# Linear attention on one core: quads of denominators, mixing in 32x32 tiles, longer rings of pieces

**Trace summary.** The page is one execution under the profiler, slowest core; times in us unless marked ns, Lnnn a source line. Parts: engine busy times, 40 slices in busy tenths (PEclk is TensorE's granted clock), DMA queues, the critical chain, the costliest instruction groups (busy, mean ns, idle before and its releaser), DMA issues. The chain is left out here.

```text
span 5330.8 us, 97583 instructions
## 1 busy us (share of the span) xinstructions
PE 5102.7 (96%) x31976; PEld 2498.0 (47%) x31976; DVE 3992.7 (75%) x5122; ACT 2791.8 (52%) x5168; POOL 3101.9 (58%) x1336
## 2 busy tenths in 40 slices
PE   6989999999999999999999999999978999999887
PEld 3434444444444444444444444444436655555333
DVE  3228888888888888888888888888835887677533
ACT  1114666666666666666666666666651334433401
POOL 0005888888888888888888888888850000000000
PEclk9997999999999999999999999999979999999998
DMA  3230010010100000000101010011121000000254
GB/s 152 94 116 20 11 28 23 13 26 12 28 23 16 24 20 19 26 14 23 28 11 28 11 26 25 13 26 43 41 96 54 12 31 22 31 22 25 81 160 158
DMA packets 97275, 217.89 MB, mean 41 GB/s; under 512 B 12848, under 2 KB 22192, under 8 KB 93616
## 3 DMA queue, kind: packets, MB, share of 16 engines
q1 hardware_dynamic: 96816, 211.85, 12.5%
HBM read 131.07 MB, written 80.22 MB: 40 GB/s over the span
## 5 line engine op out<-in xcount | busy, mean ns | idle before, releaser
L703 DVE TENSOR_REDUCE b_mx<-b_pmax 128x1 f32<-128x512 f32 x4096 | 2518.6, 682 | 499.6 <-PE b_pmax L533 495.1
L669 ACT ACTIVATE b_prob<-b_pscore 128x512 f32<-128x512 f32 x4096 | 2183.7, 609 | 1233.4 <-PE b_pscore L548 1225.0
L514 POOL TENSOR_TENSOR b_sums<-b_sums,b_prob 128x1024 f32<-128x1024 f32 x1024 | 2444.7, 2387 | 441.4 <-DVE b_sums L722 306.4
L533 PE MATMUL b_pmax<-b_kst,b_qst 96*128 96x512 f32 x4096 | 1849.3, 455 | 35.4 <-DMA b_qst<-scratch_ql 15.0
L548 PE MATMUL b_pscore<-b_qst,b_kst 98*128 98x512 f32 x4096 | 1644.6, 402 | 19.5 <-ACT b_prob L669 9.7
L533 PEld LDWEIGHTS b_pmax<-b_kst,b_qst 96*128 96x128 f32 x4096 | 776.5, 190 | 1088.2 <-DVE b_mx L703 740.0
L561 PE MATMUL b_pout<-b_prob,b_vst 128*32 128x512 f32 x8192 | 994.0, 603 | 0.0
L508 POOL TENSOR_TENSOR b_sums<-b_prob 128x1024 f32<-128x1024 f32 x256 | 607.9, 2375 | 453.2 <-ACT b_prob L669 448.3
L548 PEld LDWEIGHTS b_pscore<-b_qst,b_kst 98*128 98x128 f32 x4096 | 778.4, 190 | 144.1 <-ACT b_prob L669 56.1
L1337 DVE SCALAR_TENSOR_TENSOR d_dsum<-d_ypad,d_dw,d_dsum 128x2048 f32<-128x2048 f32 x288 | 681.7, 2367 | 10.2
L722 DVE TENSOR_TENSOR b_sums<-b_prob 128x1024 f32<-128x1024 f32 x256 | 475.6, 1858 | 49.0 <-ACT b_prob L669 49.0
(11 more groups left out here) (129 smaller groups left out, 2314.4 us busy)
## 6 DMA issues: line engine op xcount, KB each, us to landing
b_kst<-scratch_kh SPq DMA_DIRECT2D x32, 512.0 KB, 9.3
b_qst<-scratch_qh SPq DMA_DIRECT2D x128, 128.0 KB, 2.5
scratch_att<-b_outn SPq DMA_DIRECT2D x128, 128.0 KB
scratch_num<-d_num SPq DMA_DIRECT2D x64, 256.0 KB, 2.0
f_num<-scratch_num SPq DMA_DIRECT2D x8, 2048.0 KB, 10.1
f_rden<-scratch_rden SPq DMA_DIRECT2D x64, 256.0 KB, 9.4
a_x<-in_x SPq DMA_DIRECT2D x4, 2048.0 KB, 14.5
scratch_qh<-a_high SPq DMA_DIRECT2D x8, 1024.0 KB, 4.0
```

The lines of the kernel that those rows point to most:

```text
L514: pool.tensor_tensor(acc, acc, p[:, step, :], ALU.add).then_inc(pool_added, 1)
L533: pe.matmul(pmax[max_bank(place_of(u, m))][:], qst[0:SUMS, b, t * P:(t + 1) * P], kst[0:SUMS, par, j * BANK:(j + 1) * BANK], start=True, s ...
L669: act.activation(prob[:, kt % PBUF, half * BANK:(half + 1) * BANK], pscore[score_bank(hs)][:], ACT.Exp, scale=SCALE).then_inc(exped, 1)
L703: dve.tensor_reduce(mx[:, b, t, j:j + 1], pmax[max_bank(place_of(u, m))][:], AX.X, ALU.max).then_inc(max_read, 1)
```

**Starting point.**

| | before |
|---|---|
| median of three runs | 5332.25 us (5329.99 to 5335.01) |
| the profiled execution | 5332.55 us, span 5330.8 us |
| TensorE busy, 4200 to 4300 us | 99.66 of 100 us |
| VectorE busy, 4200 to 4300 us | 84.95 of 100 us |
| ScalarE busy, 4200 to 4300 us | 34.46 of 100 us |
| TensorE busy, 5040 to 5100 us | 24.59 of 60 us |

**Task.**

```python
qkv = jnp.einsum('oc,bchw->bohw', w_qkv, x)                     # 1536 channels, 64x64 pixels
qkv_ms = jnp.concatenate([qkv, _aggreg(qkv, w_dw, w_pw)], 1)    # 5x5 depthwise, then 8x8 mixing
# heads of 8 channels; q and k through relu
v1 = jnp.concatenate([v, jnp.ones_like(v[:, :, :1])], axis=2)
vk = jnp.einsum('bhdn,bhen->bhde', v1, k)
out = jnp.einsum('bhde,bhen->bhdn', vk, q)
out = out[:, :, :-1] / (out[:, :, -1:] + EPS_ATT)
out = jnp.einsum('oc,bchw->bohw', w_proj, out)                  # then batch norm and residual
```

**Modification.** Denominators: the product for one piece (128x16 weights) is replaced by one for every fourth piece, in which four products with 128x32 weights fill the four 32-partition blocks of one bank; VectorE inverts the quad in the linear stage, and the inverses of 16 heads are stored to DRAM. The project stage no longer loads, inverts and stores denominators. Mixing: the four 128x128 products of a tile become sixteen 32x32 ones at one place, and each mixed piece is read by four activations in place of one. The rings of pieces hold six in place of four, and the queries' products run two steps behind in place of three.

```diff
-    LAG = {K: 1, V: 1, Q: 3}
-    RING = 4
+    LAG = {K: 1, V: 1, Q: 2}
+    RING = 6
+    QUAD = 4
...
-            def mix(i):
-                T, n = i // CHUNKS, chunk_of("x", i)
-                if n == 0:
-                    pe.wait_ge(dlink, (T + 1) * TAPN)
-                    pe.wait_ge(x_read, T * CHUNKS + SUPER)
-                pe.matmul(pdw[n][:], bd[:, T % 2, :], dsum[:, T % 2, n * BANK:(n + 1) * BANK],
-                          start=True, stop=True).then_inc(l_done, 1)
+            def mix(T):
+                b = T % 2
+                pe.wait_ge(dlink, (T + 1) * TAPN)
+                pe.wait_ge(x_read, T * CHUNKS + SUPER)
+                for r in range(4):
+                    rows = slice(r * BLK, (r + 1) * BLK)
+                    for c in range(ALONE):
+                        mm = pe.matmul(pdw[r][c * BLK:(c + 1) * BLK, :], bdq[rows, b, :],
+                                       dsum[rows, b, c * BANK:(c + 1) * BANK], start=True, stop=True)
+                mm.then_inc(l_done, 1)
...
-                    free(number[kind, i, "den"])
-                    pe.matmul(ppost[1][0:HPG, :], den_w[:, at, :], mine, start=True, stop=True).then_inc(post_done, 1)
+                    if i % QUAD == QUAD - 1:
+                        free(number[kind, i, "den"])
+                        for c in range(QUAD):
+                            mm = pe.matmul(ppost[1][c * BLK:(c + 1) * BLK, :], den_w[:, at, :],
+                                           piece[kind][:, (i - QUAD + 1 + c) % RING, :], start=True, stop=True)
+                        mm.then_inc(post_done, 1)
...
-                if 0 <= x < LAST and x % CHUNKS >= SUPER:
-                    mix(x)
+                if 0 <= x < LAST and x % CHUNKS == SUPER:
+                    mix(x // CHUNKS)
...
-            def read_mix(i):
-                T, n = i // CHUNKS, chunk_of("x", i)
-                act.wait_ge(l_done, T * ALONE + n + 1)
-                act.activation(slot("x", i), pdw[n][:], func(i)).then_inc(x_read, 1)
...
                 if 0 <= x < LAST and x % CHUNKS >= SUPER:
-                    read_mix(x)
+                    read_conv5(x)
...
+            def invert(kind, i):
+                dve.wait_ge(post_read, number[kind, i, "den"] + 1)
+                at = den[:, quad_number[kind, i] % 2, :]
+                dve.reciprocal(at, at).then_inc(inverted, 1)
             for T in range(TILES):
                 b = T % 2
+                for p in quads_before[T]:
+                    invert(*p)
...
+            def store_quad(kind, i):
+                q, at = quad_number[kind, i], part_of(kind)
+                row = (at * GROUPS + group_of(i)) * HPG
+                sp.wait_ge(inverted, q + 1)
+                for c in range(QUAD):
+                    n = chunk_of(kind, i - QUAD + 1 + c)
+                    sp.dma_start(scr.rden[row:row + HPG, n * BANK:(n + 1) * BANK],
+                                 den[c * BLK:c * BLK + HPG, q % 2, :]).then_inc(den_stored[q % 2], 16)
...
# stage_project, SyncE and VectorE
-            for s, at in zip(den_in, (slice(0, BANK), slice(BANK, N))):
-                sp.dma_start(dens[:, 0, at], scr.den.rearrange("a g h n -> (a g h) n")[:, at]).then_inc(s, 16)
...
-                    sp.wait_ge(inv_out[b], 16 * (i + 1))
...
-            invert(0)
-            invert(1)
             divide(0, 0)
             for n in range(CHUNKS):
-                if n + 2 < CHUNKS:
-                    invert(n + 2)
```

More of the change, by code:

```diff
@@ L48, in __init__ @@
         self.num = nc.dram_tensor("scratch_num", (2, GROUPS, P, N), F32, kind="Internal").ap()
-        self.den = nc.dram_tensor("scratch_den", (2, GROUPS, HPG, N), F32, kind="Internal").ap()
         self.rden = nc.dram_tensor("scratch_rden", (2 * GROUPS * HPG, N), F32, kind="Internal").ap()
@@ L984, in stage_linear @@
             for i in posts_at[s][kind]:
-                parts = (("num", 0), ("den", 1)) if role_of(i) == Q else (("tr", 1 if kind == "x" else 0),)
+                if role_of(i) != Q:
+                    parts = (("tr", 1 if kind == "x" else 0),)
+                elif i % QUAD == QUAD - 1:
+                    parts = (("num", 0), ("den", 1))
+                else:
+                    parts = (("num", 0),)
                 for what, bank in parts:
@@ L990, in stage_linear, with inverted_before @@
                     latest[bank] = n
-    final = {(kind, i): number[kind, i, "den" if role_of(i) == Q else "tr"] for kind, i in PIECES}
+    final = {(kind, i): number[kind, i // QUAD * QUAD + QUAD - 1, "den"] if role_of(i) == Q
+             else number[kind, i, "tr"] for kind, i in PIECES}
     v_order = [p for s in range(STEPS) for p in times_at[s]]
     v_number = {p: n for n, p in enumerate(v_order)}
-    q_order = sorted((p for p in PIECES if role_of(p[1]) == Q), key=lambda p: number[(*p, "den")])
+    q_order = sorted((p for p in PIECES if role_of(p[1]) == Q), key=lambda p: number[(*p, "num")])
     q_number = {p: n for n, p in enumerate(q_order)}
+    quads = [p for p in q_order if p[1] % QUAD == QUAD - 1]
+    quad_number = {p: n for n, p in enumerate(quads)}
+    def inverted_before(kind, i):
+        return min(main_step(kind, i) // CHUNKS + 1, TILES)
+    quads_before = {T: [p for p in quads if inverted_before(*p) == T] for T in range(TILES + 1)}
+    quads_after = {T * CHUNKS + ALONE: quads_before[T] for T in range(TILES)}
+    quads_after[TILES * CHUNKS + ALONE] = [p for p in quads_before[TILES] if p[0] == "c"]
+    quads_after[STEPS] = [p for p in quads_before[TILES] if p[0] == "x"]
     def group_of(i):
@@ L1015, in stage_linear @@
         pw = sb("d_pw", [P, 2, P])
-        bd = sb("d_bd", [P, 2, P])
         bdq = sb("d_bdq", [P, 2, BLK])
@@ L1025, in stage_linear @@
         num_w = sb("d_num_w", [P, 2, P])
-        den_w = sb("d_den_w", [P, 2, HPG])
+        den_w = sb("d_den_w", [P, 2, BLK])
         num = sb("d_num", [P, OUT_RING, BANK])
-        den = sb("d_den", [HPG, OUT_RING, BANK])
+        den = sb("d_den", [P, 2, BANK])
         mask = sb("d_mask", [P, P])
@@ L1053, in stage_linear @@
         stored = [sem(f"d_stored{i}") for i in range(OUT_RING)]
+        den_stored = [sem(f"d_den_stored{i}") for i in range(2)]
+        inverted = sem("d_inverted")
         block = ctx.enter_context(nc.Block())
@@ L1076, in store @@
                 r = q % OUT_RING
-                sp.wait_ge(post_read, number[kind, i, "den"] + 1)
+                sp.wait_ge(post_read, number[kind, i, "num"] + 1)
                 sp.dma_start(scr.num[at, group_of(i), :, n * BANK:(n + 1) * BANK],
                              num[:, r, :]).then_inc(stored[r], 16)
-                sp.dma_start(scr.den[at, group_of(i), :, n * BANK:(n + 1) * BANK],
-                             den[:, r, :]).then_inc(stored[r], 16)
+            def store_quad(kind, i):
[6 more added lines that the diff above has]
+                                 den[c * BLK:c * BLK + HPG, q % 2, :]).then_inc(den_stored[q % 2], 16)
             load(0)
@@ L1088, in _ @@
                     load(T + 1)
+                for p in quads_after.get(s, ()):
+                    store_quad(*p)
                 for kind in "xc":
@@ L1092, in _ @@
                             store(kind, i)
+            for p in quads_after[STEPS]:
+                store_quad(*p)
             for r in range(OUT_RING):
-                sp.wait_ge(stored[r], len(range(r, len(q_order), OUT_RING)) * 32)
+                sp.wait_ge(stored[r], len(range(r, len(q_order), OUT_RING)) * 16)
+            for r in range(2):
+                sp.wait_ge(den_stored[r], len(range(r, len(quads), 2)) * 16 * QUAD)
         @block.gpsimd
@@ L1103, in build @@
                 if T >= 2:
-                    pool.wait_ge(l_done, (T - 1) * ALONE)
+                    pool.wait_ge(l_done, T - 1)
                     pool.wait_ge(burst_done, T - 1)
-                pool.tensor_tensor(bd[:, b, :], pw[:, b, :], mask[:], ALU.mult)
                 pool.tensor_tensor(bdq[:, b, :], pw[:, b, 0:BLK], maskq[:], ALU.mult).then_inc(bd_made, 1)
@@ L1120, in blocks @@
                 pool.tensor_tensor(num_w[:, at, :], vks[:, 0:P], mask[:], ALU.mult)
-                pool.tensor_scalar(den_w[:, at, :], hmask[:], vks[:, P:P + 1], None,
+                pool.tensor_scalar(den_w[:, at, 0:HPG], hmask[:], vks[:, P:P + 1], None,
                                    ALU.mult).then_inc(vk_used, 1)
+            pool.wait_ge(zeroed, 7)
             build(0)
@@ L1136, in _ @@
             pe.wait_ge(consts, 16 * 7)
-            pe.wait_ge(zeroed, 6)
+            pe.wait_ge(zeroed, 7)
             def conv1(i):
@@ L1228, in _ @@
         def _(act):
-            act.wait_ge(zeroed, 6)
+            act.wait_ge(zeroed, 7)
             def func(i):
@@ L1251, in read_conv5 @@
             def read_conv5(i):
-                c = i % CHUNKS
-                act.wait_ge(burst_done, i // CHUNKS + 1)
+                c = i % SUPER
+                if i % CHUNKS < SUPER:
```

(28 more changed lines are left out.)

**Effect.** The kernel needs nearly the same time, 0.37% less.

| | before | after |
|---|---|---|
| median | 5332.25 us (7 runs, 5323.89 to 5337.29) | 5311.39 us (7 runs, 5303.74 to 5317.17) |
| ratio | | 0.9963, 95% interval 0.9951 to 0.9974 |
| span of the profiled execution | 5330.8 us | 5309.0 us |

The kernel is faster by 0.37%, about 21 us, where 45 us were forecast; the measured time lies above the range.

A forecast was written before the change was run, and what follows sets the result against it. The prediction took TensorE to bound the linear stage. About 35 us gained there and about 11 at the project stage made 46 us together, for a forecast of 5287 us, range 5264 to 5308 us.

The forecast's parts named there:

- TensorE bounds the linear stage, and shortening its queue shortens the span: Linear stage, 4200 to 5000 us: TensorE is busy 98 to 100%, so less queued work shortens the span unless new waits arise.
- 70 us less 35: Linear stage: gross gain nearer 70 us than 87 after overlap, minus waits of some 17 and 18 us; about 35 remain.
- Mixing: Linear stage: small tiles cut products from 50.8 to about 13 us, 38 saved; waits ahead of bursts return some 17 us.
- the forecast's own discount of a sixth for overlap: Linear stage: product durations overlap at their ends by about a sixth, so the gross gain is nearer 70 us than 87.
- Denominators: Linear stage: quads leave a quarter of 66 us of products, so 49 go; about 18 us of gain turns into waiting.
- the feared wait: Where query pieces share a PSUM bank with the next keys' transposes, ScalarE's read is no longer hidden: about 18 us.
- Inverting is off the path: Linear stage: the added inverting costs no time, since VectorE rests about 20 us per tile.
- The project stage loses a chain of 16.2 us, and the linear stage's end adds 4; together 11 us gained: Load, reciprocal, store (3.28 + 3.36 + 9.53 us) leave the project stage; the last quad adds some 4; about 11 remain.
- ScalarE sets the pace and the kernel ends slower: Strongest way to slower: 144 added reads cost 84 us against 28 saved, kernel 5377 us; chance of slower by over 0.2%: 0.03.

**Why the prediction was right in direction and wrong in size.**

The main cause of the measured 21 us: computing the denominators in quads takes 34 us out of the stretch of the convolutions (888.7 us before, 854.8 with the change less its mixing; the queries' shorter lag alone gives 1.4 of them), and mixing in 32x32 tiles loses 13 us again, 6.4 there and 6.5 in the tail behind the last chunk, because each mixed piece now takes ScalarE four reads. With mixing put back to 128x128 the kernel took 5295.6 us, against 5311.4 with the whole change. What is left is small: the gap ahead of the first projection gives 5.1 us, the rest of the tail costs 1.9, and 2.3 are lost ahead of the first chunk and behind the first projection.

- *TensorE bounds the linear stage, and shortening its queue shortens the span.* Right: its busy time in the convolutions fell by 59.7 us and the stretch by 27.5; the 32.2 us between them are new waits. The forecast, 70 us less 35, is near in its total, but by two errors that partly cancelled: mixing came out worse and the denominators better.
- *Mixing.* Forecast as a gain: 38 us of products (some 31 after the forecast's own discount of a sixth for overlap) less 17 us of waits ahead of the bursts. This is the step that failed first, in both terms. With one read per piece instead of four (the blocks left unsorted, the products the same) the changed kernel took 5273.1 us; from that run and the one with mixing put back, the tiles earn 18 us and the reads cost 31. The tiles save 24.5 us of TensorE's busy time in the convolutions, but 7.8 of these return as idle time, mostly behind ScalarE's reads of numerators (8.1 to 13.5 us). Of the 31 us, 23 fall in the convolutions, mainly in the wait ahead of the bursts (2.4 us before, 23.5 with the change), and 8 in the tail, which the forecast left out. There TensorE has little other work, and ScalarE is the pace; TensorE also ran at half clock there a second time (granted clock 0.50 from 5013.9 to 5021.0 us, against 1.00 from 4998 to 5007 with mixing put back). A read of 32 partitions took 0.589 us, one of 128 partitions 0.597: splitting a read in four multiplies it by four. The Trainium skill says under "TensorEngine Tiling (Array Packing)", section "PSUM Bottleneck", that tiling speeds up TensorE and not the emptying of PSUM, which may become the bottleneck. The trace agrees with that: products 50.8 to 14.6 us, reads of the 5x5 branch 141.5 (112.8 + 28.7) to 226.0.
- *Denominators.* Forecast: 49 us of products (some 40 after the discount) less about 18 us that turn into waiting behind ScalarE's read of the numerator. The products came as forecast and the waits smaller: with the change less its mixing TensorE's busy time fell by 39.5 us and its idle time rose by 5.6 only; of the feared wait 8.1 us came, and another shrank by 2.2.
- *Inverting is off the path.* Right in the convolutions: VectorE's work rose by 35 us there and TensorE waits for none of it. At the end of the stage the last reciprocal and its store stand behind the last product, as forecast: from that product's end to the project stage's first issue 8.0 us passed, against 3.9 before.
- *The project stage loses a chain of 16.2 us, and the linear stage's end adds 4; together 11 us gained* (16.2 less 4 is in fact 12). The 4 us held, the 16.2 failed: the gap from the project stage's first issue to its first product shrank by 5.1 us, and TensorE's wait for that product only from 35.41 to 34.46 us, so 1 us was gained where 11 were forecast. The 16.2 us were read as path since the chain that ended last went through them. But weights and numerators, 4 MB, were loaded beside that chain, and once it is gone the first product still waits for transfers. Taking the inversion out of the kernel before shortened the gap from 31.5 to 26.9 us only, with the DMA engines 0.97 busy in it; loading 1.8 MB less of weights in the changed kernel shortened it from 26.5 to 23.1. How the rest of the gap divides stays open. The tail as a whole grew by 8.5 us: 4.1 for the last reciprocal and its store, 6.5 for the mixed reads (69.5 us with mixing put back), less 2.1 that the part up to the last product would have gained without these reads.
- *ScalarE sets the pace and the kernel ends slower.* It was the right engine to fear: its added reads cost 31 us, not 84, since it has rests in most steps and stands on the path at the end of a tile and in the tail alone.

**What to carry to other kernels.**

When an engine's work is split finer to make it cheaper, count the instructions of whoever empties it: four 32-partition reads cost four full reads, and they count where the next burst waits for the bank. A chain that ended last says what came last, not what its removal is worth: look at the transfers that ran beside it, and add up the bytes that the next product needs. Check a forecast part by part; a part sum near the truth, as that of the convolutions was, can hide two errors.

**What the runs showed of the hardware that was not expected.**

In the tail GpSimd built the weights for the last pieces in 1.47 and 2.36 us while VectorE was still in its sums; before, 0.45 and 0.33 us with VectorE just done. TensorE waited 4.12 us for it and then ran near half clock (granted clock 0.59 from 4994.65 to 5007.00 us). The timeline of the changed kernel:

```profile
4990.74 1.47 POOL L1152 TENSOR_TENSOR d_num_w<-d_vks,d_mask 128x128 f32<-128x128 f32 x1 [66.62 <-ACT d_vks L1340]
...
4992.19 2.36 POOL L1153 TENSOR_SCALAR d_den_w<-d_hmask,d_vks 128x16 f32<-128x16 f32 x1
...
4994.65 1.56 PE L1225 MATMUL d_ppost<-d_piece_x,d_num_w 128*128 128x512 f32 x2 [4.12 <-POOL d_den_w L1153]
...
5000.03 2.05 PE L1225 MATMUL d_ppost<-d_piece_x,d_num_w 128*128 128x512 f32 x2 [1.00 <-ACT d_num L1310]
```

A numerator's product takes 2.05 us there against 1.02 in the convolutions; the granted clock of the tail, from the last `conv1` on, was 0.82 against 0.99 before (1.00 is 2.4 GHz, 0.50 is 1.2 GHz). The Trainium skill states under "SBUF — State Buffer", section "SBUF: two separate sides", that GpSimd and VectorE share a pair of ports that one instruction holds for its whole length; against a GpSimd operation that reads SBUF, a VectorE operation with two SBUF inputs is among them. The two durations agree with that (one VectorE sum lasts 2.36 us), and so does the trace of the kernel before: the same two instructions took 0.45 and 0.33 us at 4318.95, where VectorE had been idle since 4314.01, and the second took 2.36 us at 4473.59, inside a run of VectorE sums that ended at 4475.76 (the first, right ahead of it, was not lengthened and took 0.45). No run here took the overlap in the tail away by itself; with mixing put back TensorE waited 4.33 us at the same place.
